# Gate and up weights stationary and tokens moving in the experts of a three-stage decoder layer, in a new order of all steps

### What is the reference?

```python
x = _layernorm(x + state_space(x, ...))            # a diagonal complex scan over the tokens
x = _layernorm(x + xattn(x, fside, ctx))           # one int8-quantised expert per batch
x = _layernorm(x + ffn(x, gate_up, down, router))

def ffn(h, gate_up_proj, down_proj, router_w):     # E = 8, H = 176, D = 256
    probs = softmax(h @ router_w.T)
    vals, idx = top_k(probs, 2); vals = vals / vals.sum(-1)
    combine = zeros((T, E)).at[arange(T)[:, None], idx].add(vals)
    for e in range(E):
        gate, up = split(h @ gate_up_proj[e].T, 2)
        out += combine[:, e:e+1] * (silu(gate) * up @ down_proj[e].T)
```

### What does the change do?

It turns the gate and up product around. The weights of 128 hidden features (gate or up, `kind`) are stationary and the 256 tokens of a batch move, so the result has hidden features on the partitions. The 11 blocks of 128 features are taken in pairs, six pairs a batch:

```diff
+PAIRS = [(c, min(c + 2, HC)) for c in range(0, HC, 2)]
-                    pe.matmul(dst, x2_hi[:, b % 2, c, tok], gu_hi[:, c, col], start=(c == 0), stop=False)
-                    pe.matmul(dst, x2_hi[:, b % 2, c, tok], gu_lo[:, c, col], start=False, stop=False)
+                if n >= BANKS and kind == 0:
+                    pe.wait_ge(act_up_ready, (n - BANKS) // 2 + 1)
+                elif n >= BANKS:
+                    pe.wait_ge(sil_ready, (n - BANKS) // 2 + 1)
+                for i, h in enumerate(range(*PAIRS[p])):
+                    for c in range(DC):
+                        pe.matmul(dst, gu_hi[:, c, kind, col], x2_hi[:, b % 2, c], start=(c == 0), stop=False)
+                        pe.matmul(dst, gu_lo[:, c, kind, col], x2_hi[:, b % 2, c], start=False, stop=False)
+                    for c in range(DC):
+                        last = pe.matmul(dst, gu_hi[:, c, kind, col], x2_lo[:, b % 2, c], start=False,
+                                         stop=(c == DC - 1))
```

The transposes of hid go. The router becomes a step of its own, and since a token's share no longer lies on a partition, the shares are turned, written to memory and read back as rows spread over the partitions of the features of their expert (18 pieces a batch). VectorE multiplies silu with up, GpSimd multiplies the result with the shares, ScalarE and VectorE split it, from SBUF and not from PSUM:

```diff
+            def router(b):
+                    for c in range(DC):
+                        pe.matmul(dst, x2_hi[:, b % 2, c, tok], router_hi[:, c], start=(c == 0), stop=False)
+                        pe.matmul(dst, x2_hi[:, b % 2, c, tok], router_lo[:, c], start=False, stop=False)
+                        last = pe.matmul(dst, x2_lo[:, b % 2, c, tok], router_hi[:, c], start=False, stop=(c == DC - 1))
+            def share_transpose(b):
+                for t in range(TT):
+                    last = pe.transpose(ps_tr[0:E, S + t * P:S + (t + 1) * P], combine[:, t], ident[:])
+            def share_out(b):
+                sp.wait_ge(share_ready, b + 1)
+                sp.dma_start(share_rows[b], share_tokens).then_inc(shares_out, 16)
+            def share_in(b):
+                sp.wait_ge(shares_out, 16 * (b + 1))
+                    if b > 0:
+                        sp.wait_ge(hid_ready, count_of(b - 1, p))
+                            sp.dma_start(shares[lo:hi, c], share_rows[b, e:e + 1].broadcast_to([hi - lo, S]))
+            def gated(b, p):
+                dve.tensor_tensor(hid[:, lo:hi], sil[:, n % 2, 0:hi - lo],
+                                  split(ps_gu[:, bank_of(b, p, 1)])[:, 0:hi - lo], ALU.mult)
+            def share_product(b, p):
+                pool.tensor_tensor(hid[:, lo:hi], hid[:, lo:hi], shares[:, lo:hi], ALU.mult)
+            def hid_lo_sub(b, p):
+                dve.tensor_tensor(hid_lo[:, lo:hi], hid[:, lo:hi], hid_hi[:, lo:hi], ALU.subtract)
```

More of the change, by code:

```diff
@@ L47, with count_of, share_pieces, bank_of @@
 assert EH % P == 0 and E + GU <= 512
[L51 to L57, removed]
 def experts_to(chunk):
     return -(-chunk * P // H)
-def count_of(b, t, g):
-    return (b * TT + t) * NG + g + 1
+def count_of(b, p):
+    return b * NP + p + 1
+def share_pieces():
+    pieces = []
+    for c in range(HC):
+        row = c * P
+        while row < (c + 1) * P:
+            e = row // H
+            end = min((e + 1) * H, (c + 1) * P)
+            pieces.append((c, row - c * P, end - c * P, e))
+            row = end
+    return pieces
 def halves(b):
     return 2 * (b + 1)
-def bank_of(b, k):
-    return (b * SLOTS + k) % BANKS
+def bank_of(b, p, kind):
+    return ((b * NP + p) * 2 + kind) % BANKS
 def decoder_block(nc, x, xT, wT, dwT, bT, c1, c2, params, d_rows, guT, dpT, out):
@@ L629, in _ @@
[L629 to L630 removed]
+            gate_up(1, 4, 0)
+            gate_up(1, 4, 1)
+            router(2)
+            expert_in(3)
+            down(1, 0, 0)
+            scale_broadcast(3)
+            gate_up(1, 5, 0)
+            gate_up(1, 5, 1)
+            share_transpose(2)
+            down(1, 0, 1)
+            gate_up(2, 0, 0)
+            gate_up(2, 0, 1)
+            down(1, 0, 2)
             as2_transpose(3)
             dws2_transpose(3)
[L633 removed]
@@ new lines, in _ @@
+            down(1, 1, 4)
+            down(1, 1, 5)
+            gate_up(2, 4, 0)
+            x2_transpose(3)
+            gate_up(2, 4, 1)
+            gate_up(2, 5, 0)
+            router(3)
+            gate_up(2, 5, 1)
+            down(2, 0, 0)
+            down(2, 0, 1)
+            down(2, 0, 2)
+            share_transpose(3)
+            gate_up(3, 0, 0)
+            gate_up(3, 0, 1)
+            down(2, 0, 3)
+            down(2, 0, 4)
+            gate_up(3, 1, 0)
+            down(2, 0, 5)
@@ L1499, in route_gap @@
             def route_gap(b):
-                for t in range(TT):
-                    dve.wait_ge(gu_done, b * SLOTS + t + 1)
-                    last = dve.tensor_copy(logits[:, t], ps_gu[:, bank_of(b, t), 0:E])
-                then(last)
+                dve.wait_ge(logits_done, b + 1)
+                then(dve.tensor_copy(logits[:], ps_tr[:, 0:TT * E].rearrange("p (t e) -> p t e", t=TT)))
                 for t in range(TT):
```

1031 lines of the change are left out of this document (470 added, 561 removed).

### What does the profiler show before the change?

One profiled execution on the slowest core, in us unless ns is written; L12 is line 12 of the kernel. 1 busy time (PEld: TensorE's weight loads), 2 busy tenths in 40 slices (PEclk: granted clock), 3 DMA queues, 4 the chain that ended last, 5 costly groups with the idle time before them and its releaser, 6 DMA issues. The chain is left out here.

```text
span 174.3 us, 3305 instructions
## 1 busy us (share of the span) xinstructions
PE 162.3 (93%) x1158; PEld 153.5 (88%) x1158; DVE 122.7 (70%) x440; ACT 88.6 (51%) x212; POOL 51.1 (29%) x107
## 2 busy tenths in 40 slices
PE   6999878899888999999999999999999999999980
PEld 6998757879777899998999999999999999999980
DVE  3984888989859888758848785598684566643732
ACT  6310779764742777744226879334664423442510
POOL 4723489895961013001013330003013020020201
PEclk9999999999999999999999999999999999999999
DMA  4999950000000000000010000000100000001000
GB/s 124 273 387 401 357 183 0 0 4 0 0 2 2 0 4 0 0 4 0 0 34 2 0 30 4 0 0 0 36 30 0 0 23 13 0 0 34 27 3 30
DMA packets 6464, 8.74 MB, mean 50 GB/s; under 512 B 560, under 2 KB 6192, under 8 KB 6192
## 3 DMA queue, kind: packets, MB, share of 16 engines
q1 hardware_dynamic: 6448, 8.53, 14.4%
HBM read 7.48 MB, written 1.05 MB: 49 GB/s over the span
## 5 line engine op out<-in xcount | busy, mean ns | idle before, releaser
L288 PE MATMUL ps_gu<-gu_hi,x_hi 128*128 128x352 f32 (+1 forms) x128 | 43.7, 342 | 1.5 <-DVE hid L1540 1.5
L289 PE MATMUL ps_gu<-gu_lo,x_hi 128*128 128x352 f32 (+1 forms) x128 | 41.3, 323 | 0.0
L1540 DVE SCALAR_TENSOR_TENSOR hid<-sil,combine,ps_gu 128x176 f32<-128x176 f32 x64 | 24.1, 391 | 13.6 <-ACT sil L761 12.9
L761 ACT ACTIVATE sil<-ps_gu 128x176 f32<-128x176 f32 x64 | 19.4, 317 | 27.2 <-PE ps_gu L293 27.2
L293 PE MATMUL ps_gu<-gu_hi,x_lo 128*128 128x352 f32 (+1 forms) x128 | 31.1, 324 | 0.1
L288 PEld LDWEIGHTS ps_gu<-gu_hi,x_hi 128*128 128x128 f32 x128 | 24.1, 188 | 2.3 <-issue 1.6
L289 PEld LDWEIGHTS ps_gu<-gu_lo,x_hi 128*128 128x128 f32 x128 | 24.2, 189 | 0.0
L318 PE MATMUL ps_out<-dp_hi,hid_hi 128*128 128x256 f32 x88 | 22.8, 293 | 0.2 <-DVE u_feat L1554 0.2
L293 PEld LDWEIGHTS ps_gu<-gu_hi,x_lo 128*128 128x128 f32 x128 | 22.3, 188 | 0.4 <-DVE x_lo L1493 0.4
L1546 DVE TENSOR_TENSOR hid_lo<-ps_tr,hid_hi 128x512 fp32r<-128x512 f32 (+3 forms) x25 | 15.5, 621 | 10.0 <-ACT hid_hi L767 10.0
L319 PE MATMUL ps_out<-dp_lo,hid_hi 128*128 128x256 f32 x88 | 21.5, 278 | 0.0
(11 more groups left out here) (254 smaller groups left out, 293.6 us busy)
## 6 DMA issues: line engine op xcount, KB each, us to landing
gu_raw<-in_guT SPq DMA_DIRECT2D x1, 2824.0 KB, 12.7
dp_raw<-in_dpT SPq DMA_DIRECT2D x1, 1408.0 KB, 15.9
u_feat<-in_xT SPq DMA_DIRECT2D x4, 256.0 KB, 4.2
w_feat<-in_wT SPq DMA_DIRECT2D x4, 256.0 KB, 10.0
out<-u_feat SPq DMA_DIRECT2D x8, 128.0 KB, 1.7
dw_feat<-in_dwT SPq DMA_DIRECT2D x4, 128.0 KB, 7.4
c_raw<-in_c SPq DMA_DIRECT2D x2, 128.0 KB, 3.5
bt<-in_bT SPq DMA_DIRECT2D x1, 128.0 KB, 2.1
```

The source lines that it names most:

```text
L288: pe.matmul(dst, x2_hi[:, b % 2, c, tok], gu_hi[:, c, col], start=(c == 0), stop=False)
L289: pe.matmul(dst, x2_hi[:, b % 2, c, tok], gu_lo[:, c, col], start=False, stop=False)
L761: act.activation(sil[:, bank_of(b, k)], ps_gu[:, bank_of(b, k), E:E + H], ACT.Silu).then_inc(sil_ready, 1)
L1540: dve.scalar_tensor_tensor(hid[:, t, e * H:(e + 1) * H], sil[:, n], combine[:, t, e:e + 1], ps_gu[:, n, E + H:E + GU], ALU.mult, ALU.mult) ...
```

### How long did it take before?

| | |
|---|---|
| median of three runs | 176.15 us (176.12 to 176.69) |
| the profiled execution | 176.1 us |
| its span, first to last instruction | 174.3 us |
| busy: TensorE, VectorE, ScalarE, GpSimd | 162.3, 122.7, 88.6, 51.1 us |
| products on TensorE in the trace | 1158 records |

### Did it help?

The edit saved 2.8% of the run time.

| | before | after |
|---|---|---|
| median, us | 176.13 (175.7 to 176.69, 4 runs) | 171.14 (170.97 to 171.41, 4 runs) |
| the profiled execution; its span, us | 176.1; 174.3 | 171.06; 169.3 |
| ratio of the runs | 1 | 0.9716, 95% interval 0.9686 to 0.9747 |

The change makes the kernel 2.8% faster, 5.0 us. The forecast was 170.2 us with a range of 165.0 to 176.5, so the sign and the size came true, 0.9 us short. The path there was not quite the one forecast. One of the rivals took place as well, and errors in the other direction covered it. In this document medians take in every run of a kernel, and ratios leave out a few slow runs that lie over 1.5% above the kernel's fastest.

A forecast was written before the change was run, and what follows sets the result against it. TensorE was taken as the bound from the first gate/up product on, before it the first batch's chain, mostly VectorE. 176.1 - 6.7 (TensorE's work) - 0.9 (chain) + 1.7 (idle) = 170.2 us, range 165.0 to 176.5.

The forecast's parts named there:

- Gate and up: TensorE's gate/up products: 528 of 256 columns at 0.113 us instead of 384 at 0.161, -2.1 us.
- Transposes, router, moved ahead: TensorE: 88 hid transposes go, -9.7 us; router products +5.3; share transposes +0.9; ten transposes moved before gate/up, -1.1.
- Idle, +1.7: TensorE behind the first gate/up product: 4.0 us idle instead of 2.3, about 1.5 of it waiting for routing.
- The chain, -0.9: First batch's chain, up to the first gate/up product: three pieces, -1.0, -0.8 and +0.9, together -0.9 us.
- (c): Start of the run: without the first ones TensorE's clock rises later, bn_stats at 15.4 instead of 14.50 us, +0.9.
- (b): VectorE ahead of x2: loses one small maximum and the ratios' second step, gains seven small floors, -0.8 us.
- (a): First gate/up product: no longer held by ones products and a late low half, -1.0 us.
- Costed at nothing: Shares through memory and other queue work, 0 us; share transposes to batch 1's rstd2 and norm, 12.4 us, covered by 13.2.
- The first: First batch's chain: TensorE's clock falls for want of ones, 2 to 6.5 us lost, 172 to 176.7 us; chance 0.20.
- The second rival: Clock down from the start through the first gate/up: 8.2 us lost, 178.4 us, slower than before; chance 0.10.
- The third: Gate/up stage: VectorE or GpSimd comes late for TensorE's banks, 174.4 us, 172 to 180; chance 0.15.
- The fourth rival: Better than forecast: router products nearly free and waits as few as before, 165 us; chance 0.10.

The follow-up runs named there:

- chain_fit: The changed kernel with 35 products on ones put into eight waits of the first batch's chain: 168.18 us, ratio 0.9557 to the kernel before.
- lo_late: The changed kernel with GpSimd's gate_up_lo(7,1) and down_lo(2) held until the first batch's shares are on the way: 169.76 us, ratio 0.9597 to the kernel before.

### Why was the prediction right, and where it was not?

**From the first gate/up product to the end of the last product, -5.0.** Both traces hold every product of this stretch. Adding up the time from the start of each product to the start of the next, with idle time apart, gives each term:

| term, us | before | after | difference | forecast |
|---|---|---|---|---|
| gate and up (384, 528 products) | 64.85 | 65.77 | +0.92 | -2.1 |
| transposes of hid (88) | 8.30 | 0 | -8.30 | -9.7 |
| down products (264) | 32.96 | 31.43 | -1.53 | 0 |
| router (48) | 0 | 5.20 | +5.20 | +5.3 |
| transposes of the shares (8) | 0 | 0.63 | +0.63 | +0.9 |
| all others (moved ahead) | 14.68 | 12.99 | -1.69 | -1.1 |
| idle | 2.21 | 3.21 | +1.00 | +1.7 |

**Gate and up: too good.** The mechanism was right and the price per product was not. In chain_fit, where the clock did not fall, the 528 products take 64.91 us, 0.123 us each with what stands between two runs of them; within a run they come at 0.118 to 0.119 us. So at the full clock the term is +0.1 and not -2.1, and the fallen clock adds 0.9 us. The failure was to take nine products at one place, 0.113 us each, for the pace of all.

**Transposes, router, moved ahead: right.** The transposes of hid gave 1.4 us less than forecast and the down products 1.5 us more; as the two stood next to each other in the kernel before, their sum, -9.8, is what can be held against the -9.7. The router, at 0.11 us a product, confirms the upper end.

**Idle, +1.7: too high by 0.7, and for another reason.** 119.24 - 116.03 = 3.2 us of idle, 4.0 forecast. The wait for the routing was forecast at 1.5 us from the length of VectorE's list; it was 2.0, and lo_late shows that nearly all of it was GpSimd's subtraction and none of it the list.

**The chain, -0.9: it came out at -1.3, and for other reasons.** (c) was taken to be on the path, +0.9. bn_stats came 1.39 us later, within its bounds, and xs 0.68 us later (22.13 and 22.81 us). The rest was lost in the kernel before as well, where ScalarE waited 0.95 us for the weights to land ahead of its first split at 18.85 us; the reason given, "since its operands are ready before TensorE is", looked at the step itself and left out what the queues behind it wait for. (b) does not follow from its own terms, since seven floors of 0.1 to 0.15 us take up the 0.8 us of the maximum. From bn_stats on, (a) and (b) should have given 1.8 us and the stretch became 2.67 shorter although the clock cost 1.33 in it: 4.0. Step by step:

| from the start of | to the start of | before | after | difference |
|---|---|---|---|---|
| bn_stats of batch 0 | xs transposes | 7.63 | 6.92 | -0.71 |
| xs transposes | second scale of the expert's gate and up | 6.41 | 6.93 | +0.52 |
| that scale | product of gate and up | 2.42 | 0.99 | -1.43 |
| that product | sum of expert and x1 | 8.02 | 8.00 | -0.02 |
| that sum | bn_stats of x2 | 2.58 | 0.74 | -1.84 |
| bn_stats of x2 | first gate/up product | 5.08 | 5.89 | +0.81 |

The last row is 4.57 us in chain_fit, with the clock at 1.00: 0.5 us are gained there, most of (a), and the fallen clock costs 1.33. Nothing is left of (b). The gain is two orders on VectorE that I had not priced. The kernel before, VectorE at the ends of the third and the fifth row; then the changed kernel at the same places:

```profile
28.54 0.48 DVE L1425 SCALAR_TENSOR_TENSOR ps_ab<-ps_ab,qsc,scale_rows 128x256 f32<-128x256 f32 x1
...
30.96 0.42 DVE L1432 TENSOR_TENSOR ps_ab<-act,ps_ab 128x256 f32<-128x256 f32 x1
...
38.98 0.70 DVE L1475 TENSOR_TENSOR ps_ab<-ps_ab,tokens 128x512 f32<-128x512 f32 x1
...
41.56 0.74 DVE L1480 BATCH_NORM_STATS2 st<-ps_ab 128x6 f32<-128x256 f32 x2
```

```profile
29.74 0.48 DVE L1453 SCALAR_TENSOR_TENSOR ps_ab<-ps_ab,qsc,scale_rows 128x256 f32<-128x256 f32 x1
...
30.73 0.42 DVE L1460 TENSOR_TENSOR ps_ab<-act,ps_ab 128x256 f32<-128x256 f32 x1
...
38.73 0.70 DVE L1503 TENSOR_TENSOR ps_ab<-ps_ab,tokens 128x512 f32<-128x512 f32 x1
39.47 0.76 DVE L1508 BATCH_NORM_STATS2 st<-ps_ab 128x6 f32<-128x256 f32 x2
```

Before, the scan of batch 2's state (0.43, 0.69 and 0.42 us) stood in the first gap; the change has put state_in(2) and with it the scan ahead, into the second row, so that 1.4 us are gained and 0.5 given back. In the second gap stood the norm statistics of batch 2's first norm and the maxima of batch 1's xs; they too stand further ahead now, and 1.8 us are gained.

**Costed at nothing.** The shares' way through memory was mis-sized: a read landed 3.3 us after its issue where 1.7 was taken from the stores. The transfers by line, SP's first 18 reads, and GpSimd's first product with what it waited for:

```profile
gu_raw<-share_rows SPq DMA_DIRECT2D x16, 128.0 KB, 3.3
```

```profile
58.17 8.73 SPq L276 DMA_DIRECT2D gu_raw<-share_rows  x18
...
62.08 1.28 POOL L1170 TENSOR_TENSOR gu_raw<-gu_raw 128x512 f32<-128x512 f32 x1 [7.30 <-DMA gu_raw<-share_rows]
```

The cover of 13.2 us over 12.4 was thereby too thin, and x2 of batch 1 came late: the wait of 0.9 us in the list above. The reads at 0.47 us and the product at 1.28 us were as forecast, and the tail was 4.7 us, as before. From the share transposes (56.02 us) to the end of x2's norm it took 14.6 us and not 12.4.

**The rivals.** The first, the clock falling in part of the chain, took place. The argument against it, that no gap was over 2.5 us, was true and worth nothing: from 17 us to the fall at about 37.2 us no wait was longer than 1.50 us. What differs is how much TensorE did: 13.1 of the 20 us up to 37 us were busy, where it was 17.4 before and 18.7 in chain_fit, both with the clock at 1.00. It cost 1.33 us ahead of the first gate/up product and 0.3 behind it, less than the 2 us at the rival's lower end, since the slow products ahead of bn_stats of x2 stood in waits for VectorE and ScalarE. The Trainium skill's rule on transposes (TensorE: Matmul & The Clock Gate, Part 4: PE-mode transpose), by which the clock would have been down through the whole chain, is not borne out in that form: up to 37 us the clock was 1.00 with transposes and other products mixed in the chain. But from 32.2 us to the fall there were transposes alone, 1.95 us of them, so no run here tells too little work from work of that kind. The second rival, the clock down throughout, did not take place. The third named the right pair of engines and the wrong place: VectorE was never late for the banks, but GpSimd held its routing up. The low halves, which now read two tensors in SBUF, did wait beside GpSimd's products with the shares: four of the 24 took 1.10 to 1.78 us, each begun while such a product ran. TensorE waited for none of them. One that began in a GpSimd product (66.34 to 67.62 us), and one with no GpSimd work beside it:

```profile
66.80 1.38 DVE L1570 TENSOR_TENSOR hid_lo<-gu_raw,hid_hi 128x512 fp32r<-128x512 f32 x1
...
72.77 0.68 DVE L1570 TENSOR_TENSOR hid_lo<-gu_raw,hid_hi 128x512 fp32r<-128x512 f32 x1
```

The fourth rival did not take place: the router's products were not free.

That the total came so close is partly luck: two errors on TensorE's side (the pace of gate and up, the clock) met gains in VectorE's order that had not been counted.

### What carries over to other kernels?

Fillers that stand in waits are not worthless for that: here the clock fell without them, and the longest wait, 1.50 us, gave no sign of it. Size those that are put back by what one costs in the trace. Before a late or an early start is priced, follow the queues of the other engines to the next thing that they wait for, here a transfer: a start ahead of it only moves the wait, a later one is passed on in full. When all orders are new, price the order on the engine that bounds the stage, here VectorE ahead of the first gate/up product. GpSimd work that fell beside short VectorE operations on the path was worth moving off them, though GpSimd had nothing else to do.

### What was not expected of the hardware?

- A VectorE operation on eight columns, 0.22 us, lasted 1.86 us beside a GpSimd subtraction of 1.82 us, and 0.98 us beside one of 0.94, and ended with it.
- The granted clock fell to 1.2 GHz after 20 us in which TensorE never waited longer than 1.50 us, and the start scatters: the same ten ones, behind the same instructions, took 4.25 us in one trace and 2.90 in another.
- Products of one shape (128 x 128 stationary, 256 columns) came at 0.113 to 0.12 us each at the full clock; using the same weights twice in a row did not change that (0.118 and 0.119).
- Reads of 128 KB that spread one row over 128 partitions landed in 3.3 us, where stores of 128 KB took 1.7.
